# Another order of the pipeline in attention 1, and the RoPE tables of attention 0 at other places

## The edit

The absolute value of a part's angles (`sizes`) becomes a step of its own, apart from the two sines (`waves`). The tables of tiles 2 to 9 are made after tile 0's rotations on VectorE and at the end of tile 0's work on ScalarE; each of the later parts is made over four iterations (three steps in each of three, then the sines) in place of three. In attention 1 the operations keep their code; every engine does them in another order, and the lags by which an operation trails reach from 0 to 11, with two more unrolled iterations.

```diff
@@ -115,14 +115,20 @@
     def sines(self, act, k):
-        part = self.parts[k]
-        n = part.stop - part.start
+        self.sizes(act, k)
+        self.waves(act, k)
+
+    def sizes(self, act, k):
+        n = self.parts[k].stop - self.parts[k].start
+        act.wait_ge(self.reduced, k + 1)
+        act.activation(self.turns[:, 0:n, :], self.angle[:, 0:n, :], ACT.Abs).then_inc(self.made, 1)
+
+    def waves(self, act, k):
+        n = self.parts[k].stop - self.parts[k].start
         y, r = self.angle[:, 0:n, :], self.turns[:, 0:n, :]
-        act.wait_ge(self.reduced, k + 1)
         if k:
...
             act.wait_ge(self.stored, 16 * k)
-        act.activation(r, y, ACT.Abs).then_inc(self.made, 1)
         act.activation(self.table[:, 0:n, 1, :], y, ACT.Sin).then_inc(self.made, 1)
@@ -317,7 +323,7 @@
         K, QK, QKV, ALL = 1, 5, 6, 10
-        EVERY = 3
+        EVERY = 4
         TABLED = EVERY * (len(rope.parts) - 2)
@@ -948,7 +954,6 @@
                     table(2)
-                    table(3)
                     low_out(p, 3)
@@ -958,9 +963,7 @@
             low_x(0)
-            split.low_scaled(dve, 2, 3)
-            rope.reduce(dve, 1)
-            split.low_scaled(dve, 3, QKV)
+            split.low_scaled(dve, 2, QKV)
             rotate(0, "k0")
@@ -969,12 +972,13 @@
             sum_squares(0, 0)
+            rope.reduce(dve, 1)
             split.low_scaled(dve, QKV, ALL)
...
                 part = c // EVERY + 2
-                iteration(c + 2, c + 1, c, part if c % EVERY < 2 and part < len(rope.parts) else None, 4 * (c % EVERY))
+                iteration(c + 2, c + 1, c, part if c % EVERY < 3 and part < len(rope.parts) else None, 3 * (c % EVERY))
             with dve.Fori(TABLED, NT - 2) as c:
@@ -1072,7 +1076,7 @@
-            def iteration(t, p, c, part=None):
+            def iteration(t, p, c, part=None, turns=None):
                 if t is not None:
@@ -1083,7 +1087,7 @@
                 if part is not None:
-                    rope.sines(act, part)
+                    rope.waves(act, part)
                 if t is not None:
@@ -1119,6 +1123,8 @@
                     turned_out(p, 3)
+                if turns is not None:
+                    rope.sizes(act, turns)
                 if t is not None:
@@ -1130,7 +1136,6 @@
             split.high_only(act, 2, QKV)
-            rope.sines(act, 1)
             squares(0, "k0")
@@ -1148,6 +1153,7 @@
             moved_rq(0)
+            rope.sines(act, 1)
             act.wait_ge(const_in, 16 * 9)
@@ -1156,7 +1162,8 @@
                 part = c // EVERY + 2
-                iteration(c + 2, c + 1, c, part if c % EVERY == 2 and part < len(rope.parts) else None)
+                iteration(c + 2, c + 1, c, part if c % EVERY == 3 and part < len(rope.parts) else None,
+                          part if c % EVERY == 2 and part < len(rope.parts) else None)
             with act.Fori(TABLED, NT - 2) as c:
@@ -1670,7 +1677,7 @@
-    LAGS = 10
+    LAGS = 12
     STRIDE = STRIP + 2
@@ -1830,16 +1837,16 @@
             def iteration(g, odd):
-                if g[3] is not None:
-                    root_x(g[3])
-                if g[8] is not None:
-                    root_y(g[8])
+                if g[7] is not None:
+                    root_y(g[7])
+                if g[5] is not None:
+                    root_d(g[5])
                 if g[4] is not None:
                     add_beta(g[4])
+                if g[0] is not None:
+                    gather(g[0])
                 if g[1] is not None:
-                    gather(g[1])
-                if g[6] is not None:
-                    root_d(g[6])
+                    root_x(g[1])
@@ -1952,25 +1959,25 @@
             def iteration(g, odd):
-                if g[9] is not None:
-                    turn_y(g[9], (v_xlo, g[4]), (v_ylo, g[10]), (v_log, g[10]))
+                if g[7] is not None:
+                    weigh(g[7], 0)
+                if g[11] is not None:
+                    route(g[11], (v_ylo, g[11]), (v_log, g[12]), (v_xlo, g[6]))
+                if g[7] is not None:
+                    weigh(g[7], 1)
+                if g[5] is not None:
+                    turn_x(g[5], (v_log, g[11]), (v_xlo, g[6]), (v_ylo, g[11]))
                 if g[6] is not None:
-                    turn_context(g[6])
-                if g[4] is not None:
-                    query_key(g[4], (odd + 4) % 2)
-                if g[9] is not None:
-                    route(g[9], (v_ylo, g[9]), (v_log, g[10]), (v_xlo, g[4]))
-                if g[6] is not None:
-                    result(g[6])
+                    value(g[6], (odd + 6) % 2)
+                    scores(g[6])
+                if g[7] is not None:
+                    turn_context(g[7])
+                if g[10] is not None:
+                    turn_y(g[10], (v_xlo, g[5]), (v_log, g[11]), (v_ylo, g[11]))
                 if g[5] is not None:
-                    weigh(g[5], 0)
-                if g[3] is not None:
-                    turn_x(g[3], (v_log, g[9]), (v_ylo, g[9]), (v_xlo, g[4]))
-                if g[5] is not None:
-                    weigh(g[5], 1)
-                if g[4] is not None:
-                    value(g[4], (odd + 4) % 2)
-                    scores(g[4])
+                    query_key(g[5], (odd + 5) % 2)
+                if g[7] is not None:
+                    result(g[7])
@@ -2085,44 +2092,44 @@
             def iteration(g, odd):
+                if g[6] is not None:
+                    normalize(g[6])
+                if g[4] is not None:
+                    low_x(g[4])
                 if g[8] is not None:
-                    low_y(g[8])
-                if g[4] is not None:
-                    cap(g[4], 1)
+                    stats_y(g[8])
+                if g[5] is not None:
+                    cap(g[5], 0)
+                if g[3] is not None:
+                    stats_x(g[3])
+                if g[8] is not None:
+                    mean_y(g[8])
+                if g[3] is not None:
+                    mean_x(g[3])
+                if g[5] is not None:
+                    cap(g[5], 1)
+                if g[9] is not None:
+                    low_y(g[9])
+                if g[7] is not None:
+                    add_delta(g[7])
                 if g[6] is not None:
-                    add_delta(g[6])
+                    stats_d(g[6])
+                if g[3] is not None:
+                    standard_x(g[3])
+                if g[6] is not None:
+                    mean_d(g[6])
+                if g[9] is not None:
+                    keep_logits(g[9])
                 if g[2] is not None:
-                    standard_x(g[2])
+                    add_row(g[2], 0)
                 if g[1] is not None:
-                    add_row(g[1], 0)
-                if g[0] is not None:
-                    fetch(g[0])
-                if g[8] is not None:
-                    keep_logits(g[8])
-                if g[1] is not None:
-                    add_row(g[1], 1)
+                    fetch(g[1])
+                if g[6] is not None:
+                    center(g[6])
                 if g[5] is not None:
-                    stats_d(g[5])
-                if g[1] is not None:
-                    stats_x(g[1])
-                if g[5] is not None:
-                    mean_d(g[5])
-                if g[6] is not None:
-                    stats_y(g[6])
-                if g[5] is not None:
-                    center(g[5])
-                if g[4] is not None:
-                    reciprocals(g[4])
+                    reciprocals(g[5])
                 if g[2] is not None:
-                    low_x(g[2])
-                if g[4] is not None:
-                    normalize(g[4])
-                if g[6] is not None:
-                    mean_y(g[6])
-                if g[1] is not None:
-                    mean_x(g[1])
-                if g[3] is not None:
-                    cap(g[3], 0)
+                    add_row(g[2], 1)
@@ -2213,10 +2220,14 @@
             def iteration(g, odd):
+                if g[3] is not None:
+                    high_x(g[3])
+                if g[4] is not None:
+                    keep_value(g[4])
+                if g[5] is not None:
+                    turned_context(g[5])
                 if g[8] is not None:
                     high_y(g[8])
-                if g[5] is not None:
-                    turned_context(g[5])
                 if g[4] is not None:
@@ -2227,10 +2238,6 @@
                     standard_y(g[7])
-                if g[2] is not None:
-                    high_x(g[2])
-                if g[3] is not None:
-                    keep_value(g[3])
```

## The computation

```python
x = x + tanh(g_xattn[0]) * L0_xattn(layernorm(x), ctx_2048, ...)   # "attention 0": 16 query heads, 4 key heads of 128, RMS norm, RoPE
x = x + tanh(g_ffn[0])   * L0_ffn(layernorm(x), ...)               # 8 experts, top 2
x = x + tanh(g_xattn[1]) * L1_xattn(layernorm(x), ctx_2048, mask, ...)   # "attention 1"
x = x + tanh(g_ffn[1])   * L1_ffn(layernorm(x), ...)               # 12 experts, top 2, with capacities
return x
...
def _rope(x, pos):                                # in attention 0
    freqs = pos.astype(jnp.float32)[:, None, :, None] * inv_freq
    emb = jnp.concatenate((freqs, freqs), axis=-1)
    return x * jnp.cos(emb) + _rotate_half(x) * jnp.sin(emb)
...
# attention 1: 16 heads of 16
q, k, v = proj(hs, Wq, bq, S), proj(at, Wk, bk, T), proj(at, Wv, bv, T)
scores = jnp.clip(jnp.einsum('bhsd,bhtd->bhst', q, k) / scale, -50.0, 50.0)
scores = jnp.clip(jnp.where(attend, scores, -10000.0), -50.0, 50.0)
probs = softmax(scores); probs = probs / (probs.sum(axis=-1, keepdims=True) + 1e-08)
ctx = jnp.einsum('bhst,bhtd->bhsd', probs, v)
delta = clip(residual_scale, 0.0, 0.3) * (ctx.reshape(B, S, H) @ Wo.T + bo)
delta = layernorm(delta) * ln_gamma + ln_beta
```

## Baseline

| what | value |
|---|---|
| time, median of 3 runs | 1763.15 us (1762.4 to 1765.23) |
| the profiled execution: its time, its span | 1763.41 us, 1761.6 us |
| mean granted TensorE clock, share of full | 0.976 |
| TensorE busy (modelled) | 1657.5 us, 94% |
| VectorE, ScalarE, GpSimd busy | 1254.4, 1078.1, 912.1 us (71%, 61%, 52%) |
| attention 1, from the first row statistics to the last logits | 1374.4 to 1645.3 us |

### Profiler output for the unedited kernel

How to read it: one execution, slowest core, us unless ns; L and a number is a source line. 1 busy time by engine, 2 the same in 40 slices (tenths; PEclk the granted TensorE clock), 3 DMA queues, 4 the chain that set the end, 5 groups by cost and what they waited for, 6 DMA issues and landing times. The chain is left out here.

```text
span 1761.6 us, 45504 instructions
## 1 busy us (share of the span) xinstructions
PE 1657.5 (94%) x13650; PEld 1233.2 (70%) x13650; DVE 1254.4 (71%) x2638; ACT 1078.1 (61%) x3183; POOL 912.1 (52%) x1272
## 2 busy tenths in 40 slices
PE   3899999999999999999997889999999699999799
PEld 1577777777777777777776446666666588888477
DVE  6687878787877778787876755444444588887766
ACT  4677777876777777776776543333332476777343
POOL 4677777676767676676762022222220476675100
PEclk8899999999999999999999899999999799999899
DMA  5010202020111101010130541111111111111011
GB/s 189 15 40 20 63 20 63 20 57 19 39 28 30 35 23 39 19 39 19 39 100 7 185 126 60 59 58 59 59 58 43 55 56 53 45 54 31 1 37 60
DMA packets 108658, 88.98 MB, mean 51 GB/s; under 512 B 48128, under 2 KB 99008, under 8 KB 108576
## 3 DMA queue, kind: packets, MB, share of 16 engines
q1 hardware_dynamic: 102096, 70.20, 13.5%
q0 software_dynamic: 6480, 17.70, 3.4%
HBM read 61.77 MB, written 26.08 MB: 50 GB/s over the span
## 5 line engine op out<-in xcount | busy, mean ns | idle before, releaser
L1052 ACT ACTIVATE score<-score,nb,rqT 128x128 f32<-128x128 f32 x512 | 223.8, 447 | 1.3 <-DVE nb L850 1.3
L564 PE MATMUL proj<-shared_hi,kv_hi 128*128 128x512 f16 x512 | 196.6, 384 | 16.4 <-DVE shared_lo L182 7.5
L564 PE MATMUL proj<-shared_lo,kv_hi 128*128 128x512 f16 x512 | 196.4, 384 | 0.0
L564 PE MATMUL proj<-shared_hi,kv_lo 128*128 128x512 f16 x512 | 196.2, 383 | 0.0
L1467 POOL DMA_INDIRECT e_rows<-y,index x67 | 63.3, 945 | 244.8 <-PE e_turn_x L1497 244.8
L463 POOL TENSOR_TENSOR q<-q 128x512 f32<-128x512 f32 x128 | 159.0, 1275 | 19.4 <-DVE q L828 19.4
L867 DVE TENSOR_TENSOR attnT_lo<-outp,attnT_hi 128x512 f16<-128x512 f32 x128 | 87.9, 686 | 93.8 <-ACT attnT_hi L1066 93.8
L1573 ACT ACTIVATE e_iThi<-e_turn_i 128x512 f16<-128x512 f32 x71 | 42.4, 597 | 165.2 <-PE e_turn_i L1505 165.2
L679 PE MATMUL outp<-shared_hi,attnT_hi 128*128 128x256 f16 x512 | 140.0, 273 | 1.5 <-DVE attnT_lo L867 1.4
L679 PE MATMUL outp<-shared_lo,attnT_hi 128*128 128x256 f16 x512 | 139.7, 273 | 0.0
L679 PE MATMUL outp<-shared_hi,attnT_lo 128*128 128x256 f16 x512 | 139.7, 273 | 0.0
(11 more groups left out here) (327 smaller groups left out, 5158.1 us busy)
## 6 DMA issues: line engine op xcount, KB each, us to landing
sorted<-e_result SPq DMA_DIRECT2D x71, 128.0 KB, 1.7
raw<-rope_tables SPq DMA_DIRECT2D x192, 32.0 KB, 2.0
split_b_stage<-in_e_w SPq DMA_DIRECT2D x10, 512.0 KB, 4.8
xt<-in_x SPq DMA_DIRECT2D x32, 128.0 KB, 2.3
ctx<-in_ctxT SPq DMA_DIRECT2D x32, 128.0 KB, 2.2
xres<-in_x SPq DMA_DIRECT2D x32, 128.0 KB, 2.1
y<-yn SPq DMA_DIRECT2D x32, 128.0 KB, 1.8
split_b_stage<-in_e_wo SPq DMA_DIRECT2D x8, 512.0 KB, 3.7
```

What stands on the lines that cost most here:

```text
L564: i = pe.matmul(out, left(c, a), right(c, b), start=(n == 0), stop=(n == len(steps) - 1))
L1052: i = act.activation(part, part, ACT.Exp, bias=nb[:, w % 2, m:m + 1], scale=rqT[:, w // 2, pair:pair + 1], accum_out=es[:, w % 2, m:m + 1])
```

## Timing with the edit

Run time stayed within half a per cent, up by 0.48%.

The kernel after takes 1772.82 us (median of 5 runs, 1772.01 to 1773.93). The ratio to the kernel before is 1.0048, 95% interval [1.0037, 1.0058]: slower, by about 8.5 us of 1763 by the ratio; the two medians lie 9.7 us apart. The profiled execution has a span of 1770.9 us against 1761.6.

A forecast was written before the change was run, and what follows sets the result against it. Prediction: VectorE delays attention 0's first projections, later tables leave TensorE idle, TensorE bounds attention 1's steady part. Savings 4 + 3 + 2 less 2 for filling and draining give 7 us: 1756 us, range 1745 to 1765.

The forecast's parts named there:

- The start of attention 0: VectorE's 7.1 us angle reduction moves behind tile 0's rotations, 3 to 3.5 us given back; net about 4 us saved.
- ScalarE's remaining work for tile 0: What the moved tables of tiles 2 to 9 would meet behind tile 0's rotations; 3 to 3.5 us given back.
- The gain of 7.1 us on VectorE: Attention 0's start: reduction of tiles 2 to 9, 18.47 to 25.57 us, leaves the stretch before the first rotation.
- as estimated (3 to 3.5): Us given back by ScalarE's three passes just before iteration 1, from 1.22 us a pass over 128x1024 on VectorE.
- The later tables: TensorE idles 5.5 of 246.6 us while they are made; smaller steps and separate absolute value save about 3 us.
- Attention 1: Steady part bound by TensorE; a better order takes only a few tenths of a microsecond from a 7.8 us tile.
- 2 us saved and 2 us lost: Attention 1: new order saves 2 us in all; two more iterations in filling and draining cost about 2 us.
- The lost overlap of the weighted sum with the value product: Attention 1, slower case: 0.3 us a tile gives back 10 us, longer drain 4 us more: 1770 us.

## Looking back

### Why the prediction was wrong

The forecast was 7 us faster, 1756 us in a range of 1745 to 1765; the kernel became slower, 1772.82 us against 1763.15 in the median, a ratio of 1.0048 [1.0037, 1.0058].

**The start of attention 0, forecast 4 us faster, was 10.2 us slower, and this is the main cause.** The failing step was that the tables of tiles 2 to 9, once moved, would meet only "ScalarE's remaining work for tile 0". Their sines also release a store, and on SyncE's DMA queue that store stands ahead of tile 1's loads of x, context and raw tables, an order that the change did not touch. With the sines ending at 53.5 us instead of 28.7, the load of x of tile 1 was issued at 58.72 us instead of 34.19, the context and the raw tables right behind it, and tile 1's first rotation started at 72.87 instead of 63.43. With the tables of tiles 2 to 9 moved and nothing else, the kernel took 1774.17 us, 1.0053 times the time before [1.0037, 1.0068]; with the whole change and tile 1's loads put ahead of the store, it took 1764.07 us, 0.9994 times [0.9984, 1.0004].

**The gain of 7.1 us on VectorE was mis-sized too.** The prediction took VectorE's reduction and the low halves of the weights behind it as what the first rotation waits for. With the reduction gone the low halves were ready at 21.95 us, but the rotation started at 27.59, 3.5 us earlier than before, because it also needs GpSimd's products of tile 0's tables, whose DMA lands at about 25.0 us in both kernels. ScalarE's three passes at their new place take 3.1 us (50.47 to 53.5 us), as estimated (3 to 3.5). So the two nearly cancel instead of leaving 4 us: the gate with which ScalarE ends its work on tile 0 starts at 55.06 us against 55.07 before. With the loads put ahead of the store even this is not reached: the gate starts at 56.78 us and tile 2's statistics at 85.78 against 83.36 before, while three kernels with the old start show 83.02, 83.36 and 84.71. In that trace TensorE's granted clock from the first rotation to the end of ScalarE's work on tile 0 was 0.76 (28.19 to 52.12 us) against 0.80 before (31.07 to 53.34), and thirteen of tile 0's projection products came about 0.43 us apart, at the lower clock (1.2 GHz), after 6.80 us in which TensorE was idle, before they came every 0.22 (2.4 GHz); in the kernel before it was seven, after 2.55 us. No run shows how much of this belongs to the change.

**The later tables were right in mechanism and a little small in size.** Each later part is reduced in three steps in each of three iterations in place of four in two, and its absolute value is taken an iteration ahead of its sines. The forecast was 3 us; TensorE's idle time in a stretch of 246.64 us fell from 5.5 to 2.5 us, twelve iterations became 3.5 us shorter, and with this part alone the kernel took 1760.73 us, about 3.9 us less than before (0.9978 [0.9968, 0.9987]).

**Attention 1 was right in its limit.** TensorE works without a gap in both orders, so the new order had next to nothing to win; the forecast was 2 us saved and 2 us lost, the traces show 1.9 us more for the stage and 7.89 us a tile instead of 7.84. With the new order alone the kernel took 1766.38 us, 1.0006 times the time before [0.9997, 1.0015], so the times do not settle its sign; the six traces do for the steady part, 157.6 us for 20 tiles in each of the three with the new order and 156.6 to 156.7 in each of the three with the old. The lost overlap of the weighted sum with the value product, named as the way to 1770 us, is there: before, the value product started at 1486.21 us while the sum ran on to 1486.6, and in the new order a transpose lies between them. But the new order also packs the six router products into 0.3 us where they took 0.6 (1502.46 to 1502.77 with attention 1 alone changed, against 1482.31 to 1482.87 before), which gives part of it back. That these two make up the balance was read from single tiles and not tested alone.

The 0.65 us more in experts 0, which the change does not touch, are within the spread between executions: from the last logits of attention 0 to the last store of experts 0 the six kernels traced take 394.1 to 395.6 us. What stays open is how much of the last 2 us at the start is more than such a spread.

### What to carry to other kernels

When work that ends in a store is moved later, read the issuing queue as one more engine with its own order: whatever is listed behind the store waits with it, even if it needs nothing from it. The first late operation need not be the one that counts: here x made tile 1's statistics 5.5 us late, and with the context and the raw tables behind it the first rotation was 9.4 us late. Before counting a removed delay as gained, look for the second thing that the same consumer waits for, here the tables next to the projection. An order searched for an engine that is already without gaps has only overlaps to win or lose, and those go both ways.

### What the runs showed of the hardware

GpSimd's products of 128x128 elements took three times as long while VectorE made low halves of weights (25.57 to 29.84 us in the kernel before). GpSimd there, and in the kernel after, where VectorE was idle:

```profile
25.00 0.96 POOL L450 TENSOR_TENSOR tab<-raw,qw 128x128 f32<-128x128 f32 x1 [9.98 <-DMA raw<-rope_tables]
25.93 1.43 POOL L452 TENSOR_TENSOR tab<-raw,qw 128x128 f32<-128x128 f32 x1
...
30.53 0.45 POOL L452 TENSOR_TENSOR tab<-raw,kw 128x128 f32<-128x128 f32 x1
```

```profile
24.98 0.45 POOL L456 TENSOR_TENSOR tab<-raw,qw 128x128 f32<-128x128 f32 x1 [9.97 <-DMA raw<-rope_tables]
...
27.04 0.46 POOL L458 TENSOR_TENSOR tab<-raw,kw 128x128 f32<-128x128 f32 x1
```

One product takes 0.45 us alone and 1.43 beside VectorE's operation with two SBUF inputs. That is the 3.5 us by which the first rotation came earlier: the six products ended at about 31.0 us before and 27.5 after, and the rotation started 0.1 us after them in both. VectorE pays too: its three passes beside the products took 4.27 us, 1.42 each, where four with GpSimd idle took 4.63 us, 1.16 each. The Trainium skill states in SBUF — State Buffer, section SBUF: two separate sides, that the two engines share a port pair as an exclusive lock, held for a whole instruction, also against VectorE operations with two SBUF inputs; the times fit that, since a product and a pass, 1.43 and 1.42 us, then go in step. No run here varied that alone.
